# A load of 512 KB of weights issued as two halves from two engines' queues

**Profile.** One profiled execution on the slowest core, in us unless ns is written; L12 is line 12 of the kernel. 1 busy time (PEld: TensorE's weight loads), 2 busy tenths in 40 slices (PEclk: granted clock), 3 DMA queues, 4 the chain that ended last, 5 costly groups with the idle time before them and its releaser, 6 DMA issues.

```text
span 449.8 us, 7107 instructions
## 1 busy us (share of the span) xinstructions
PE 443.9 (99%) x2048; PEld 370.2 (82%) x2048; DVE 321.6 (72%) x757; ACT 238.0 (53%) x456; POOL 253.1 (56%) x217
## 2 busy tenths in 40 slices
PE   9999999999999999999999999999999999999995
PEld 7888888888888888888888888888888888888885
DVE  4756777777686776767677777776877767676785
ACT  4745446364553735646366464654547445563645
POOL 0684548565483664747457464673737736483543
PEclk9999999999999999999999999999999999999999
DMA  7920103303041030411213121131301314011022
GB/s 269 407 95 1 48 1 116 120 1 140 0 164 73 35 106 23 164 47 47 93 47 140 47 75 65 47 140 47 115 24 73 122 38 140 1 48 47 2 93 94
DMA packets 10675, 37.71 MB, mean 84 GB/s; under 512 B 1184, under 2 KB 1440, under 8 KB 10656
## 3 DMA queue, kind: packets, MB, share of 16 engines
q1 hardware_dynamic: 10512, 37.36, 22.9%
q10 hardware_dynamic: 144, 0.13, 0.1%
HBM read 29.10 MB, written 8.39 MB: 83 GB/s over the span
## 4 chain that ended last, share of the span: by engine, by line
PE 99%; DVE 0%; POOL 0%; POOLq 0%; issue 0%
PE ring L313 50%; PE zt L313 38%; PE fin L313 10%; POOL rstd L740 0%; POOLq L1132 0%; DVE xo L967 0%; DVE stats L943 0%; DVE xo L980 0%; DVE xo L931 0%; DVE var_eps L972 0%
## 5 line engine op out<-in xcount | busy, mean ns | idle before, releaser
L759 POOL TENSOR_TENSOR sqsum<-sqsum,sq 128x512 f32<-128x512 f32 x111 | 144.4, 1301 | 164.4 <-ACT sq L616 164.0
L556 ACT ACTIVATE rel_hi<-ring 128x512 fp32r<-128x512 f32 x128 | 76.4, 597 | 190.4 <-DVE ring L865 190.3
L842 DVE TENSOR_TENSOR rel_lo<-ring,rel_hi 128x512 fp32r<-128x512 f32 x128 | 88.4, 691 | 77.5 <-ACT sq L616 72.4
L865 DVE TENSOR_TENSOR ring<-ring,adj_sb 128x512 f32<-128x512 f32 x128 | 88.6, 692 | 29.9 <-PE ring L313 29.1
L313 PE MATMUL ring<-y_hi,xt_hi 128*128 128x512 f32 x256 | 100.0, 390 | 0.0
L313 PE MATMUL ring<-y_hi,xt_lo 128*128 128x512 f32 x256 | 99.8, 390 | 0.0
L313 PE MATMUL ring<-y_lo,xt_hi 128*128 128x512 f32 x256 | 99.6, 389 | 0.0
L313 PE MATMUL zt<-rel_hi,xn_hi 128*128 128x512 f32 (+1 forms) x256 | 98.9, 386 | 0.0
L313 PE MATMUL zt<-rel_hi,xn_lo 128*128 128x512 f32 (+1 forms) x256 | 98.8, 386 | 0.0
L313 PE MATMUL zt<-rel_lo,xn_hi 128*128 128x512 f32 (+1 forms) x256 | 98.8, 386 | 0.0
L616 ACT ACTIVATE sq<-ring 128x512 f32<-128x512 f32 x112 | 66.4, 593 | 0.0
(11 more groups left out here) (74 smaller groups left out, 494.2 us busy)
## 6 DMA issues: line engine op xcount, KB each, us to landing
raw<-xT SPq DMA_DIRECT2D x16, 512.0 KB, 4.3
xo<-x SPq DMA_DIRECT2D x16, 512.0 KB, 3.3
out<-xo SPq DMA_DIRECT2D x15, 512.0 KB, 2.6
raw<-x SPq DMA_DIRECT2D x14, 512.0 KB, 3.4
adj_sb<-adj SPq DMA_DIRECT2D x8, 512.0 KB, 9.5
wqk_sb<-wqk SPq DMA_DIRECT2D x1, 512.0 KB, 3.6
wv_raw<-wvT SPq DMA_DIRECT2D x1, 256.0 KB, 9.2
out<-xo SPq DMA_DIRECT2D x1, 256.0 KB, 2.0
```

The lines of the kernel that those rows point to most:

```text
L556: return nc.scalar.activation(dst, src, ACT.Copy)
L759: nc.gpsimd.tensor_tensor(sqsum[h][:, :], sqsum[h][:, :], sq[(ADDS * h + j - 1) % 2][:, :], ALU.add).then_inc(added, 1)
L842: return nc.vector.tensor_tensor(dst, src, hi.bitcast(F32), ALU.subtract)
L865: nc.vector.tensor_tensor(t, t, adj_sb[:, j, (k % 2) * HALF:(k % 2 + 1) * HALF], ALU.mult).then_inc(masked, 1)
```

**Old kernel.**

| | us |
| --- | --- |
| median of 3 runs | 450.86 |
| lowest and highest | 450.81 to 451.28 |
| the profiled execution's own time | 451.05 |
| its span in the trace | 449.8 |
| TensorE matmul busy | 443.9 (99%) |
| VectorE busy | 321.6 (72%) |
| GpSimd busy | 253.1 (56%) |
| ScalarE busy | 238.0 (53%) |

**Task.**

```python
def _L0_gnn_ref(neuron_states, adjacency, Wq, Wk, Wv):
    q = jnp.einsum('bnd,ed->bne', neuron_states, Wq)
    k = jnp.einsum('bnd,ed->bne', neuron_states, Wk)
    v = jnp.einsum('bnd,ed->bne', neuron_states, Wv)
    rel = jnp.einsum('bnd,bmd->bnm', q, k)
    rel = adjacency.T[None, :, :] * rel
    rel = rel / jnp.linalg.norm(rel, axis=2, keepdims=True)
    return jnp.einsum('bnm,bmd->bnd', rel, v)
x = _layernorm(x + _L0_gnn_ref(x, adj, L0_gnn_Wq, L0_gnn_Wk, L0_gnn_Wv), axis=-1)
```

**Patch.** The load of the weights is cut into partitions 0 to 63 and 64 to 127. SyncE issues the first half where it issued the whole; ScalarE issues the second half as its first instruction, on its own queue. Each half has its own semaphore, and TensorE waits for both before G.

```diff
-        wqk_in = sem("wqk_in")
+        wqk_in = [sem(f"wqk_in{i}") for i in range(2)]
...
-            sp.dma_start(wqk_sb[:, :, :, :], wqk[:, :, :, :]).then_inc(wqk_in, 16)
+            sp.dma_start(wqk_sb[0:P // 2, :, :, :], wqk[0:P // 2, :, :, :]).then_inc(wqk_in[0], 16)
             for c in range(2):
                 load_xt(c, 0)
...
             keep_warm(WARM)
-            pe.wait_ge(wqk_in, 16)
+            for i in range(2):
+                pe.wait_ge(wqk_in[i], 16)
...
         @block.scalar
         def _(act):
+
+            nc.scalar.dma_start(wqk_sb[P // 2:P, :, :, :], wqk[P // 2:P, :, :, :]).then_inc(wqk_in[1], 16)
+
```

**Outcome.** About level: a run takes 0.46% more time than it did.

The changed kernel takes 453.21 us (median of 14 runs, 451.75 to 455.06), the kernel before 450.88 us in the same comparison (14 runs, 450.71 to 451.72). The ratio is 1.0046, with a 95% interval of 1.0035 to 1.0056: slower by 0.46%, or about 2.3 us. The runs of the changed kernel fall into two groups of seven, 451.75 to 452.61 and 453.80 to 455.06, with nothing between; those of before lie within 1.01 us. The profiled execution took 454.04 us (span 452.7), so its trace shows the upper group.

What follows compares the result with a forecast made beforehand. TensorE's chain was taken as the bound, so the time moves with the first projection's start. Warm-up and x cap the gain: 0 to 0.3 us saved, likeliest 0.1, giving 450.8 us, range 450.3 to 451.3.

Steps and rivals of the forecast that it cites:

- the bytes are the same, and all loads use the same transfer engines: Weights and x loads at the start: about 400 GB/s in all, so two queues do not shorten the transfer.
- for half of the partitions the issue should be shorter: Issue of the weights' load, 0.38 us for all partitions: shorter for half, so x loads issue perhaps 0.1 to 0.2 us sooner.
- weights that came earlier would find TensorE's array busy: Start of G: the warm-up runs to 4.53 us, so earlier weights could save at most a tenth or two.
- The rival: Second half's load, behind ScalarE's table load or the x loads: lands about 1.3 us later, time 452.1 us; slower given 0.06.

**Why the prediction was wrong.**

The prediction was 450.8 us, with 450.3 to 451.3 as its range and 0.91 for no difference. The kernel took 453.21 us against 450.88, slower by 0.46% (0.35 to 0.56).

**The main cause.** A load that covers 64 of the 128 partitions is slow in itself, and that leaves TensorE idle and often at its lower rate. TensorE first runs a warm-up on zeros, then forms G, the product of the query and key weights, for which it needs all the weights. The second half of the weights landed at 5.50 us where the whole load had landed at 4.39, although each half has half the bytes. With the same two queues, halves of the same size and the same moment of issue, but the cut made along the second dimension so that each half covers all 128 partitions, both halves landed by 4.6 us, and the kernel took 451.46 us against 451.08, a ratio of 1.0006 (0.9997 to 1.0016). With both partition halves issued by SyncE alone the loss stayed (453.50 us against 451.22, ratio 1.0046), so the second queue is not the cause. With nothing else in flight the second half still took 4.8 us to land, so competition with the loads of x is not either.

**The step "the bytes are the same, and all loads use the same transfer engines".** This step failed: it put the lateness of a half at nothing, and the second half was 1.1 us late. It took about 400 GB/s as the rate of any load, and nothing else to depend on the shape. From 3 to 5 us the kernel before moved 422 GB/s and the changed one 270, with the transfer engines as busy (share 1.04 and 1.00). The rate is only a part of the 1.1 us, though. By the packets of the two traces, about 0.3 us lies ahead of the first packet (2.11 us against 1.79), 0.3 in the moving, and 0.5 between the end of the last packet and the landing (0.83 us against 0.36). The Trainium skill, SBUF — State Buffer, section "Door 1: The DMA port swizzle", says that partitions 0 to 63 reach only eight of the sixteen ports on the memory's side and 64 to 127 the other eight, and gives 196 GB/s for a load over 64 partitions against 328 for one over all, at 1 MiB. By that rule the trace agrees in proportion: 270 of 422 is 0.64, 196 of 328 is 0.60. The same page, under "Can I just issue two DMAs to hit both halves?", says that two such loads at once bring only 6% more; here the two halves alone moved 266 GB/s from 3 to 4 us, where the whole load and x had moved 426, so the direction holds.

**The step "for half of the partitions the issue should be shorter".** This step failed as well: it took 0.57 us against 0.38 for the whole, on either engine, and alone as well as beside another. Halves over all partitions took 0.38 and 0.41. So x was issued at 1.37 us and not sooner, 0.19 us later than before. Its first piece came in at 6.77 us, 1.08 us later than before; so most of that delay arose after the issue. It cost nothing in the profiled execution, where the projection waited for G.

**The cap, "weights that came earlier would find TensorE's array busy".** The warm-up did end at 4.53 us in both kernels. But the step was used only for the gain. The same reading gives the loss: weights that land after 4.53 us leave the array idle at once. They did so for 1.10 us.

**The missing term.** The prediction's one way to a loss priced late weights one for one. In the profiled execution G started 1.10 us later and also took 3.75 us in place of 2.25, a further 1.50, since its weight loads took 330 ns each and not 216. A run in which only the warm-up was cut from four matmuls to three, with the weights on time, had a gap of 0.86 us, a G of 3.78 us and 452.60 us against 451.22: the gap alone costs 1.38 us. Six warm-up matmuls in the changed kernel brought G back to 2.27 us. That the 330 ns are the 1.2 GHz level is seen in a run that issued the whole load from ScalarE: there loads of 194 ns stand under a granted clock of 1.00 and loads of 332 ns under 0.50. The Trainium skill, TensorE: Matmul & The Clock Gate, Part 1, calls the lower rate the default state, which activity lifts; the trace agrees, as the last loads of the warm-up took 332 ns in the kernel before and the rate rose at 5.1 us, in the course of G.

**When a gap costs the rate.** In the profiled executions it mattered whether the rate had risen before the gap. Where TensorE had stood idle for at most 0.14 us before it, the rate rose at 5.1 us (the kernel before), 5.8 (halves over all partitions) and 6.8 (six warm-up matmuls). In two executions it rose before the warm-up was over or just as it ended, at 3.7 us (the whole load from ScalarE) and 4.5 (both halves from SyncE), and G then began at the full rate after gaps of 2.03 and 0.97 us, though in the first of them the rate fell again at 7.1 us, in the middle of G. In the three where the gap came first it rose at 8.3 us (three warm-up matmuls), 8.9 (x held back) and 10.3 (the changed kernel). Each figure is of one execution, and what sets the moment within a kind is open.

**The rival.** The strongest way to the other side was put at 452.1 us: the second half about 1.3 us late, behind ScalarE's table load or behind the loads of x. Its lateness was nearly right (1.1 us) and its cause wrong: ScalarE issued its half at 0.75 us, ahead of the table load at 1.35, and with x held back the half was as late. It lacked the term of TensorE's rate, and it was given only 0.06.

**The two groups of runs.** Seven runs of the changed kernel took 451.75 to 452.61 us and seven 453.80 to 455.06. The lower group fits the late weights alone (450.88 plus 1.1 is 452.0). The upper one fits them with G and the first passes of the projection at the lower rate (plus 1.5 and 0.4 is 453.9). The profiled run of the upper group, at 454.04 us, had G at that rate. With both halves from SyncE the runs part in the same way, three at 452.15 to 452.65 and six at 453.49 to 453.94, and the profiled one, at 452.65, had its G in 2.02 us at the full rate. That this is what parts the groups in each run is an inference, as only one run of each kernel was profiled.

**Open.** Why a half counts as landed only about 0.8 us after its last packet (nothing moved from 4.8 to 5.5 us in the run with the weights alone, and the landing was at 5.57), where a load over all partitions needs about 0.4, wasn't tried. Nor was why x moved slowly even when the halves were through: it moved 266 GB/s from 4.7 to 5.5 us in the changed kernel.

**What to carry to other kernels.**

Cut a load along a dimension that leaves all 128 partitions in each part: here the cut by partitions cost 0.46%, and the cut by the other dimension nothing. Neither cut gained anything, since the transfer engines already ran at about 420 GB/s and the array was busy until 4.53 us. Where a warm-up is cut to end just as the data arrive, count a delay of the data twice: once for the wait, and once for the work after it at TensorE's lower rate if that rate has not risen yet. A longer warm-up kept G at the full rate in the changed kernel, but it held TensorE until 6.24 us, so it is no free cover for late data.

**What the runs showed of the hardware that I had not expected.**

- A load of 256 KB over 64 partitions took 0.57 us to issue, one of 256 KB over 128 partitions 0.38 to 0.41, and one of 512 KB over 128 partitions 0.38.
- Over 64 partitions it landed 3.8 us (the first) and 4.8 us (the second) after its issue in the changed kernel, where 512 KB over 128 partitions took 3.6. The landing of the second came 0.8 us after its last packet; over 128 partitions it was 0.4.
- An idle gap of 0.86 us at the end of the warm-up was enough to keep G at 330 ns per weight load for its whole 3.78 us. A gap of 2.03 us after the rate had risen left the first loads of G at 194 ns.
- A load on a second queue does not go ahead of what the first queue moves. The whole weights on ScalarE's queue, with x on SyncE's, landed after 5.4 us, where they had taken 3.6 in front of x on one queue.
